# Router weights of a fused scan kernel: scaling and sum moved from VectorE to ScalarE, mean and transpose moved in the schedule

### Which function is being tuned?

```python
xn = layernorm(x)
# scan part, per channel d and state n (16 states)
xp = xn @ x_proj_w.T;  dt_in, B, C = split(xp, [128, 16, 16])
dt = softplus(dt_in @ dt_proj_w.T + dt_proj_b)
h[t] = exp(dt[t] * A) * h[t-1] + dt[t] * B[t] * xn[t]
y[t] = sum_n h[t] * C[t] + D * xn[t]
# router part, per token
scores = softmax(xn @ router_weight.T + router_bias)        # 64 experts
topk_w, topk_idx = top_k(scores, 8)
ffn = xn * topk_w.sum(-1) + dense(topk_w, topk_idx) @ expert_bias
out = x + y + ffn
```

### What does the change do?

The weight scaling (`wdt[:, 0:64]`) and the weight sum (`wdt[:, 96:97]`) become two ScalarE instructions, `act_w`; VectorE keeps the two reciprocals and the mask, with the mask last, and its wait between them is gone. `dve_w` moves from phase 35 to 36, `act_w` stands at phase 37, `act_mean` goes from 35 to 24, `pe_wt` from 36 to 39, `act_wt` from 38 to 41, and the transfers behind it three later.

```diff
     def pe_wt(r):
-        T.wait_ge(v_w, r + 1)
-        T.wait_ge(a_md, r + 1)
+        T.wait_ge(a_w, r + 1)
         pe_scr(("wt", r))
@@ tensor_program, scratch_order
-                if ph == 36:
+                if ph == 39:
                     pe_wt(r)
@@ act_mean: its last instruction no longer signals a_md
+    def act_w(r):
+
+        A.wait_ge(v_w, r + 1)
+        A.activation(wdt[:, 0:NE], e64[:], AF.Copy, bias=0.0, scale=smx[:, 11:12])
+        A.activation(wdt[:, 96:97], smx[:, 10:11], AF.Identity, bias=smx[:, 12:13],
+                     scale=smx[:, 11:12]).then_inc(a_w, 1)
@@ scalar_program, first block
             for p in range(4):
+                if r >= 1 and p == 3:
+                    act_w(r - 1)
                 act_ev(r, 2 * p)
@@
         act_mean(NTT - 1)
+        act_w(NTT - 1)
         act_wt(NTT - 1)
@@ scalar_program, loop
+                if ph == 24:
+                    act_mean(r)
                 if ph == 35:
                     act_xt2(r)
                     act_sm(r)
-                    act_mean(r)
-                if ph == 38:
+                if ph == 37:
+                    act_w(r)
+                if ph == 41:
                     act_wt(r)
@@ dve_w
         V.wait_ge(a_sm, r + 1)
         if r >= 1:
-            V.wait_ge(p_scr, filled(("wt", r - 1)))
-        V.reciprocal(smx[:, 11:12], smx[:, 9:10]).then_inc(v_loc, 1)
-        V.scalar_tensor_tensor(e64[:], lg, smx[:, 7:8], e64[:], Op.is_ge, Op.mult).then_inc(v_loc, 1)
-        V.reciprocal(smx[:, 12:13], mo(r, 5)).then_inc(v_loc, 1)
-        V.wait_ge(v_loc, 4 * r + 4)
-        V.scalar_tensor_tensor(wdt[:, 96:97], smx[:, 10:11], smx[:, 11:12], smx[:, 12:13], Op.mult, Op.add)
-        V.tensor_scalar(wdt[:, 0:NE], e64[:], smx[:, 11:12], None, Op.mult).then_inc(v_w, 1)
+            V.wait_ge(a_w, r)
+        V.reciprocal(smx[:, 11:12], smx[:, 9:10])
+        V.reciprocal(smx[:, 12:13], mo(r, 5))
+        V.scalar_tensor_tensor(e64[:], lg, smx[:, 7:8], e64[:], Op.is_ge, Op.mult).then_inc(v_w, 1)
@@ vector_program, loop
-                if ph == 35:
+                if ph == 36:
                     dve_w(r)
```

More of the change, by code:

```diff
@@ L167, in build_program @@
     a_ev0, a_set, a_e1 = sem("a_ev0"), sem("a_set"), sem("a_e1")
-    a_md, a_ml = sem("a_md"), sem("a_ml")
+    a_w, a_ml = sem("a_w"), sem("a_ml")
     v_sc, v_fin, v_mx, v_w = sem("v_sc"), sem("v_fin"), sem("v_mx"), sem("v_w")
@@ L360, in sync_program @@
                     sp_bc(r)
-                if ph == 40:
+                if ph == 43:
                     sp_wr(r)
-                if ph == 41 and r % NTT == NTT - 1:
+                if ph == 44 and r % NTT == NTT - 1:
                     sp_ws(r // NTT)
@@ L618, in act_mean @@
         A.activation(wdt[:, NE + 2 : NE + 3], mh16[:, 1:2], AF.Identity, bias=wdt[:, NE + 1 : NE + 2],
-                     scale=-1.0).then_inc(a_md, 1)
+                     scale=-1.0)
+    def act_w(r):
[3 more added lines that the diff above has]
+                     scale=smx[:, 11:12]).then_inc(a_w, 1)
     def act_wt(r):
@@ L753, in dve_mx @@
         V.max(smx[:, 0:8], lg).then_inc(v_loc, 1)
-        V.wait_ge(v_loc, 4 * r + 1)
+        V.wait_ge(v_loc, r + 1)
         V.tensor_scalar(smx[:, 8:9], smx[:, 0:1], -1.0, None, Op.mult).then_inc(v_mx, 1)
```

### Where does the old version spend its time?

How to read it: one execution, slowest core, us unless ns; L and a number is a source line. 1 busy time by engine, 2 the same in 40 slices (tenths; PEclk the granted TensorE clock), 3 DMA queues, 4 the chain that set the end, 5 groups by cost and what they waited for, 6 DMA issues and landing times.

```text
span 1630.9 us, 50484 instructions; the slowest of 8 cores (1624.4 to 1630.9 us)
## 1 busy us (share of the span) xinstructions
PE 1374.3 (84%) x18512; PEld 959.6 (59%) x18576; DVE 1420.1 (87%) x1401; ACT 1071.4 (66%) x2330; POOL 1366.7 (84%) x651
## 2 busy tenths in 40 slices
PE   0557989898987899989897898989899788888887
PEld 0445656565665666656565565656566566666664
DVE  4558898989898999989888989898989899999997
ACT  2555767676777767676768676767676855555553
POOL 1017988797988988888898898979798899999998
PEclk9879999999999999999999999999999999999999
DMA  7665322222225322323234322222121411111110
GB/s 250 160 156 148 79 67 66 73 60 86 60 86 140 65 83 52 99 47 92 54 95 105 74 60 80 59 86 61 41 60 32 143 41 41 41 41 41 40 35 15
DMA packets 124036, 126.90 MB, mean 78 GB/s; under 512 B 75346, under 2 KB 108754, under 8 KB 121554
## 3 DMA queue, kind: packets, MB, share of 16 engines
q1 hardware_dynamic: 123794, 123.66, 29.3%
HBM read 89.80 MB, written 33.82 MB: 76 GB/s over the span
## 4 chain that ended last, share of the span: by engine, by line
PE 43%; issue 17%; ACT 14%; DVE 12%; POOL 7%; DMA 3%; another core or an unknown queue 1%; SPq 1%; ACTq 0%; POOLq 0%; DVEq 0%
PE be L460 17%; PE acc L489 15%; DVE ring L799 8%; ACT ring L676 6%; POOL ring L881 6%; PE scr L390 3%; PE fpj L410 3%; ACT bd L637 3%; DVE bns L742 2%; DMA xt_sb<-x 2%; PE acc L481 2%; PE scr L440 1%; POOL us L868 1%; PE acc L475 1%
## 5 line engine op out<-in xcount | busy, mean ns | idle before, releaser
L799 DVE TENSOR_TENSOR_SCAN ring<-ring,hst,be 128x512 f32<-128x512 f32 x1024 | 1241.7, 1263 | 136.3 <-PE be L460 64.8
L881 POOL TENSOR_TENSOR ring<-ring,crep 128x1024 f32<-128x1024 f32 x512 | 1203.3, 2373 | 154.3 <-DVE ring L799 151.0
L676 ACT ACTIVATE ring<-dts,a_neg 128x512 f32<-128x512 f32 x1024 | 674.3, 711 | 52.0 <-DVE ring L799 51.8
L460 PE MATMUL be<-bd,uts 64*128 64x128 f32 x8192 | 610.8, 290 | 73.5 <-DVE ring L799 65.7
L460 PEld LDWEIGHTS be<-bd,uts 64*128 64x128 f32 x8192 | 513.9, 192 | 205.5 <-issue 204.7
L489 PE MATMUL acc<-ring,idf 64*64 64x256 f32 x8192 | 566.5, 392 | 36.1 <-POOL ring L881 30.0
L489 PEld LDWEIGHTS acc<-ring,idf 64*64 64x64 f32 x8192 | 280.2, 134 | 166.6 <-issue 57.6
L410 PE MATMUL fpj<-wcat,xn 128*128 128x224 bf16 x512 | 90.6, 271 | 43.3 <-ACT stg L573 34.8
L568 ACT ACTIVATE xn<-scr 128x512 bf16<-128x512 f32 x96 | 57.1, 594 | 104.1 <-PE fpj L410 94.4
L868 POOL TENSOR_TENSOR us<-dts,xnt 128x512 f32<-128x512 f32 x64 | 82.5, 1288 | 38.0 <-ACT dts L649 30.4
L661 ACT ACTIVATE hst<-ring 128x2 f32<-128x2 f32 x384 | 75.7, 197 | 54.0 <-DVE ring L799 53.9
(11 more groups left out here) (78 smaller groups left out, 480.3 us busy)
## 6 DMA issues: line engine op xcount, KB each, us to landing
xt_sb<-x SPq DMA_DIRECT2D x14, 2048.0 KB, 10.6
xns<-stg SPq DMA_DIRECT2D x128, 128.0 KB, 2.6
xnt<-xns SPq DMA_DIRECT2D x64, 256.0 KB, 3.6
crep<-bcs SPq DMA_DIRECT2D x32, 512.0 KB, 4.9
xnp<-xns SPq DMA_DIRECT2D x128, 128.0 KB, 3.1
out<-f SPq DMA_DIRECT2D x128, 128.0 KB, 2.6
ring<-wcat SPq DMA_DIRECT2D x4, 896.0 KB, 15.9
bd<-x SPq DMA_DIRECT2D x1, 2048.0 KB, 30.7
```

Source lines behind the costliest of these rows:

```text
L460: mi = T.matmul(be[q & 1][:, h * 512 + c * 128 : h * 512 + (c + 1) * 128], half(uts, g & 1)[h * 64 : h * 64 + 64, c * 128 : (c + 1) * 128] ...
L676: A.activation(half(aE[q % 3], i), half(dts, g & 1), AF.Exp, bias=0.0, scale=a_neg[:, n : n + 1]).then_inc(a_ex, 1)
L799: V.tensor_tensor_scan(half(hE[q % 3], i), half(aE[q % 3], i), be[q & 1].rearrange("p (t n) -> p n t", n=2)[:, i, :], hst[:, n : n + 1], O ...
L881: G.tensor_tensor(hC[q % 5], hE[q % 3], crep[:, j * 1024 : (j + 1) * 1024], Op.mult).then_inc(g_c, 1)
```

### How fast was the old version?

| what | value |
|---|---|
| time, median of 3 | 1629.99 us |
| the profiled execution | 1632.59 us; its span on the slowest core 1630.9 us (cores 1624.4 to 1630.9) |
| busy: PE / DVE / ACT / POOL | 84% / 87% / 66% / 84% |
| chain that ended last | PE 43%, issue 17%, ACT 14%, DVE 12%, POOL 7% |
| scans, L799 | 1024 instructions, 1263 ns each, idle before them 136.3 us in all |
| GpSimd products, L881 | 512 instructions, 2373 ns each, idle before them 154.3 us, of it 151.0 us for the scans |

### What was expected?

It took TensorE, VectorE and GpSimd as all over 80% busy, the chain of waits passing between them, and standing on VectorE around a tile's weights. 1630 - 17.5 (VectorE time saved) + 2.5 (ScalarE late) = 1615 us, range 1603 to 1628.

### What happened to the run time?

The edit saved 1.6% of the run time.

| | before | after |
|---|---|---|
| median, same series of runs | 1630.78 us (1629.6 to 1637.03, 4 runs) | 1604.97 us (1604.14 to 1607.06, 4 runs) |
| ratio | | 0.9836, 95% interval 0.9809 to 0.9863 (the two medians alone give 0.9842) |
| span of the slowest core | 1630.9 us | 1602.6 us (cores 1593.9 to 1602.6) |
| VectorE busy | 1420.1 us | 1386.8 us |
| GpSimd products idle for the scans | 151.0 us | 119.8 us |

A forecast was written before the change was run, and what follows sets the result against it.

The forecast's parts named there:

- the sum's 2.1 us are GpSimd's, and vanish with the move: Main loop, VectorE's weight sum: its 2.08 to 2.12 us per tile end with the GpSimd product; the change takes it off VectorE.
- the mask, now last, would still start ahead of the GpSimd instruction: VectorE's weight group: the masking starts about 0.1 us later, still just ahead of the GpSimd product.
- one wait of 0.85 us: Masking on VectorE: where GpSimd is behind, it waits for the rest of one instruction, as once before.
- The strongest way to the other side: Masking inherits GpSimd's 2.1 us, exponentials come 0.5 us late per tile: 1634 us; slower at all had chance 0.07.
- The time saved per tile, 2.1 us: VectorE's weight work: 0.9 us against about 3.0 before, saving 2.1 us per tile, 25 us for twelve.
- seven tenths of VectorE's saved time reach the end: The two-step buffer between TensorE and the scans prevents working ahead, so 17.5 us of the 25 us reach the end.
- ScalarE would be late by 2.5 us in all: ScalarE waits for VectorE one step before a scan needs its exponentials; late some 0.2 us per tile, 2.5 us in all.
- the later transposes relieve TensorE: Weight transpose: TensorE waited 1.82 us there for VectorE; the transposes no longer hold it up.
- The mean at phase 24: ScalarE's three-part mean moves into idle time of ScalarE; no size given.

### Why was the prediction right, and where its terms were off?

**The cause.** What made the kernel 25.8 us faster is that VectorE no longer waits for GpSimd inside its weight instructions. With the two instructions moved and the old schedule kept, the kernel took 1602.43 us; with the new schedule and the instructions left on VectorE, 1649.09 us. With one instruction of the sum's form put back behind the mask, it took 2.33 us at the median, 0.26 of it its own, and the kernel took 1626.29 us. With the same instruction in front, it took only 0.26 us, but the mask fell behind the GpSimd instruction's start, grew from 0.27 to 2.32 us, and the kernel took 1630.41 us. And with the sum alone moved, the scaling left behind grew from 0.24 to 2.17 us and the kernel took 1636.56 us. Mask, sum and scaling all showed the price and all went without it; it belonged to the one that came after GpSimd had started. TensorE's granted clock rose a little too, from 0.968 of its full 2.4 GHz in the profiled run before to 0.977 after (means of the eight cores). It can't be the main cause: with the small instruction in front half of that rise was left (0.972) and nothing of the gain.

**That the sum's 2.1 us are GpSimd's, and vanish with the move: right.** The Trainium skill, "SBUF — State Buffer", section "Who interferes with whom", says that VectorE and GpSimd share a pair of ports as an exclusive lock, and that a VectorE instruction with two inputs in SBUF takes part in it against a GpSimd instruction that reads SBUF, while one with a single SBUF input outside the two-port modes doesn't. The traces agree with each half: sum and mask, with two SBUF inputs, end with the GpSimd instruction whenever they start after it (307.65 + 2.12 against 307.38 + 2.37 us in the kernel before, and in all twelve tiles there the sum ended within 0.02 us of the product); scans, whose second input is in PSUM, keep 1263 ns beside it; the reciprocals, with one input, keep 0.13 to 0.16 us. The scaling has one input and waited like the sum; whether it ran in a two-port mode, no trace shows.

**That the mask, now last, would still start ahead of the GpSimd instruction: right, by 0.08 to 0.12 us.** These are the margins in the tiles where GpSimd's next start can be read beside the mask. It kept 0.27 us at the median. I had named one wait of 0.85 us, of a mask behind a late GpSimd, as a thing that happened once; it happened in three of the twelve tiles before, and in three after, with 0.76 to 0.78 us. The strongest way to the other side was that the mask inherits the wait and the kernel takes 1634 us. A 0.26 us instruction in front brought just that about: 1630.41 us.

**The time saved per tile, 2.1 us: too small.** I set 3.0 us before against 0.9 after. Over the first four tiles of the loop on core 4, from the first reciprocal to the end of the last weight instruction, VectorE was away for 2.89, 3.87, 2.76 and 3.32 us before, 3.21 on average, and for 0.43, 0.38, 0.38 and 0.88 us after, 0.52 on average; the other eight tiles repeat these to within 0.05 us. That is 2.7 us a tile and 32.3 us for twelve, not 25. I had set the time before 0.2 us too low and allowed 0.4 us too much for the time after, most of it for the mask waiting behind a late GpSimd.

**That seven tenths of VectorE's saved time reach the end: too small.** With the extra instruction behind the mask 21.3 of 24.7 us reached the end, 86%. In the change itself it was 25.8 of 32.3 us, 80%, with whatever ScalarE now costs already in it. Two shares this close aren't told apart by runs that scatter over 3 us and more.

**That ScalarE would be late by 2.5 us in all: right in kind, its size not separated.** Over the whole execution, on the average of the eight cores, the scans waited 45.7 us for ScalarE before and 52.6 us after, 7 us more, and 66.9 us for TensorE before and 61.6 us after, 5 us less. Single cores lie from 38 to 51 us before and from 51 to 55 us after for ScalarE, so one core against another says little. The full account is VectorE's: on the average of the cores its busy time fell by 32.8 us (1419.7 to 1386.9) and its idle time rose by 3.7 us (208.6 to 212.3), so that the span fell by 29.1 us (1628.3 to 1599.2). How much of the 3.7 us is ScalarE's lateness, and how much is waiting that a faster VectorE would have met anyway, no run shows.

**That the later transposes relieve TensorE: right in the trace, worth nothing in the time.** The wait of 7.1 us for VectorE at the weight transpose (200 to 1250 us) is gone. Yet the kernel with the two instructions moved and the old phases is as fast (ratio to before 0.9833, interval 0.9817 to 0.9850, against 0.9836, interval 0.9809 to 0.9863), although TensorE stands 12.3 us at that transpose there, for ScalarE. And with the new schedule alone TensorE's wait at the transpose was gone too, while its waits for the scans rose from 52.9 to 75.2 us. The mean at phase 24 and the rest of the schedule bought nothing either.

Of the sum 1630 - 17.5 + 2.5 = 1615 us, then, the mechanism held and two sizes were cautious in the same direction: 2.1 for 2.7 us a tile, and 0.7 for some 0.86 passed on. With these and the 2.5 us left as they were the sum gives 1630 - 27.8 + 2.5 = 1604.7 us, which would account for the 10 us between 1615 and 1605; the range, 1603 to 1628, held the result only near its lower end.

### What carries over to other kernels?

Where VectorE and GpSimd both run all the time, look for small VectorE instructions whose length in the loop is many times that in the prologue (here 2.1 against 0.22 us), and compare their ends with those of GpSimd's instructions. Count the tail of a VectorE group against the moment at which the scan or product ahead of it releases GpSimd: whatever starts before that is nearly free, and the first instruction after it that GpSimd can hold up (here those with two SBUF inputs, and the 64-column scaling) pays for the rest of GpSimd's. So it doesn't help to take away the instruction that shows the long time if another one stands behind it; the group has to end before GpSimd starts, and adding even 0.2 us ahead of it can give the whole gain back.

### What was not expected of the hardware?

- How little lies between free and full price: 0.2 us more ahead of the mask cost 25 us of 1605 (twelve tiles, 2.1 us each).
- The scaling, a one-input instruction of 128x64 f32 with a scalar per partition, waits for GpSimd too: 2149 to 2181 ns in all twelve tiles when it came after the product's start. The one-column tensor_scalar behind the maximum stayed at 153 to 155 ns in the kernel after, though GpSimd was in the middle of an instruction each time.
- A waiting VectorE instruction gets its turn between two GpSimd instructions that stand back to back: it waited out one of 1.29 us and ended at 309.82 us, while GpSimd's next began at 309.67 us. No weight instruction in these traces took longer than 2.43 us, against 2.36 to 2.39 us of one GpSimd product. Two of them in a row can still wait out two GpSimd instructions, one each, as sum and scaling did in three of the twelve tiles before (2.12 and 1.33 us).
- The new phases cost 18 us while the weights were computed on VectorE (1649.09 us; 1647.99 us with the transpose a step earlier), and nothing measurable once they weren't. In the slow kernel the longest single wait of TensorE for a scan rose from 1.8 to 3.9 us and ScalarE's from 1.5 to 4.7 us. VectorE was busy only 3.4 us longer. Whether the later step of VectorE's weights, the earlier mean, or the later transpose, copy and transfers do it stays open.
